# Half the contraction of six mean and variance products moved to VectorE, under a new order list, in a fused cross-attention and RWKV kernel

## The chip, the cores and the metric

One core of one Trainium2 chip. The metric is the device time of one execution in microseconds, the median of several runs. The profiled execution is one more run, taken with the hardware profiler.

## The reference

Two layers run one after the other on 64 sequences of 64 tokens with 256 features. The first is cross-attention with 16 heads over the context and the tokens together, with a residual, an RMS norm and an MLP with a hidden width of 1024. The second is an RWKV block: a layer norm, a shift by one token, five learned mixes, a recurrence per head over the tokens, a norm per head, a gate, an output product, a second layer norm and a channel mix. The six places that matter here are means over features:

```python
def rmsnorm(x, w):
    var = jnp.mean(jnp.square(x), axis=-1, keepdims=True)
    return x * jax.lax.rsqrt(var + EPS) * w
def _ln(x, w, b):                      # twice: ln1 and ln2
    m = jnp.mean(x, axis=-1, keepdims=True)
    v = jnp.mean((x - m) ** 2, axis=-1, keepdims=True)
    return (x - m) * jax.lax.rsqrt(v + EPS) * w + b
# norm per head, after the recurrence
gm = jnp.mean(y, axis=-1, keepdims=True)
gv = jnp.mean((y - gm) ** 2, axis=-1, keepdims=True)
y = ((y - gm) * jax.lax.rsqrt(gv + EPS)).reshape(B, L, C) * gn_w + gn_b
```

The mean of a head is taken out of the weights and the starting state beforehand, so the kernel computes only its variance.

## The kernel before

Features lie on the 128 partitions, in two halves of 128 (`DC = 2`, index `c` or `kc`). The columns of a tile are 512 tokens (`N`): 8 sequences of 64. So there are eight groups of 8 sequences, and everything is done for groups 0 to 7, all in float32.

The work of a group is cut into named steps. `RUN` is one hand-written list of pairs "step:group"; each engine walks the list from the front and issues the steps that it has, so the list is the program order of every engine and of the queue of transfers on SyncE. Steps of three groups stand mixed in it: the attention and MLP of group g, the first part of the RWKV block of group g-1, its end and the channel mix of g-2 or g-1. The order also decides which of the eight PSUM banks a product gets: the list is read once, and a bank is taken that comes free first by the places in the list.

The steps around the change, in the order of a group:
- attention: `q`, `k0`, `k1`, `v0`, `v1`, then four chunks of `score`, `max` (VectorE), `exp` (ScalarE), `recip` (VectorE), `pnorm` (GpSimd), `probT`, `pv`; `out`, and `resid` on VectorE;
- RMS norm: `rsq` (ScalarE squares the residual), `rms` (TensorE), `inv_rms` (ScalarE), `norm` (VectorE); then `mlp1_0` to `mlp1_3`, `mlp2_0`, `mlp2_1`, and `x1_0`, `x1_1` on VectorE;
- ln1: `ln1_mean` (TensorE), `ln1_cent` (VectorE), `ln1_sq` (ScalarE), `ln1_var` (TensorE), `ln1_rstd` (ScalarE), `ln1_norm` (VectorE), `ln1_out`, `ln1_shift`; then `maa1`, the mixes `mix0`, `mix1`, `mixg`, the projections `rk`, `rv`, `rr`, `rg`, `dec`, `decay`;
- the recurrence in eight parts: `spread0` to `spread7` (SyncE copies v from SBUF to SBUF, repeated over partitions, into two buffers), `kv0` to `kv7` (GpSimd), `scan` and `read` (VectorE), and a fold for every two parts, `wkv0` to `wkv3` (TensorE);
- the head norm: `gn_sq`, `gvar`, `gn_rstd`, `gn_norm`, `gn_out`, `gate`, `wo`, `x2`; ln2: `ln2_mean`, `ln2_cent`, `ln2_sq`, `ln2_var`, `ln2_rstd`, `ln2_norm`, `ln2_out`, `ln2_shift`; the channel mix `fr`, `fk`, `fv`, `x3`.

The queue on SyncE holds the `spread` steps and the loads and stores: `load_keys` (tokens and mask of the next group), `load_resid` (x of the group after, which waits for `x3` of three groups before it), `next_state`, `store`. It issues in order and stands at the first step whose wait is not met.

Each of the six means is a product with a constant 128 x 128 matrix, which sums over partitions and gives the mean on all of them. The two halves of the features are two matmuls added up in PSUM (`mean_of`, line 568; its matmul is line 570); a float32 matmul shows in the trace as two instructions, so one `mean_of` is four rows of line 570. All dense projections go through the helper at line 475. A group takes six of them: `rms`, `ln1_mean`, `ln1_var`, `gvar`, `ln2_mean`, `ln2_var`. Semaphores carry a count per group (`PER`), and `at(name, g, k)` is the k-th count of group g.

Of the kernel before, what the change touches and what calls it, by code (L numbers as in the profile page):

```python
# [12 lines left out]
DC = D // P  # L13
# [46 lines left out]
for _n, _w in C_PARTS:  # L60
# [18 lines left out]
    mask_ready=1, qx_ready=2, kT_ready=4, v_ready=4, max_ready=16, sum_ready=16, recip_ready=16, prob_ready=16,  # L79
# [48 lines left out]
for _i in range(HC):  # L128
# [144 lines left out]
def bass_attention_rwkv_kernel(nc, tokens, xres_in, mask_in, state_in, weights, vectors, consts, out):  # L273
    with ExitStack() as ctx:
# [32 lines left out]
        x = sb("x", [P, 3, DC, N])  # L307
# [164 lines left out]
        def _(pe):  # L472
# [95 lines left out]
            def mean_of(t, src, weight=None):  # L568
                for kc in range(DC):
                    mm = nc.tensor.matmul(t[:, :], const("mean") if weight is None else weight, src[:, kc, :],  # L570
                                          start=(kc == 0), stop=(kc == DC - 1))
# [828 lines left out]
```

## Time and profile before

| | |
|---|---|
| median of three runs | 1172.51 us (1171.08 to 1174.08) |
| the profiled execution | 1174.72 us, of which the span from the first to the last instruction is 1172.9 us |
| mean granted clock of TensorE in it | 0.938 of full speed |
| TensorE busy | 1007.5 us (86%), 5128 matmul instructions |
| VectorE busy | 738.3 us (63%), 1014 instructions |
| ScalarE busy | 607.1 us (52%), 1677 instructions |
| GpSimd busy | 413.7 us (35%), 292 instructions |

Times in rows are microseconds from the start of the span unless a row says ns. PE is TensorE, DVE is VectorE, ACT is ScalarE, POOL is GpSimd, SPq the queue of SyncE. "Idle before, releaser" is how long the engine stood before an instruction and what it was waiting for. A tile's name is that of the program (`bank` is a PSUM bank, `st` a part of the recurrence, `vb` the repeated v, `sq_t`, `x`, `ring`, `attn` are what the means are taken of).

### The profile page before, as it was taken

The page shows a single profiled execution, that of the slowest core. Times are in us where ns is not written, and L with a number is a line of the kernel's source. Part 1 is how long each engine was busy: PE and PEld are TensorE (multiplying, and loading weights), DVE is VectorE, ACT ScalarE, POOL GpSimd, SP SyncE. Part 2 cuts the span into 40 slices and gives each one's busy share as a digit, 9 for nine tenths or more (in the row PEclk, how much of TensorE's full clock was granted, in tenths as well). Part 3 has the DMA queues.
Part 4 walks back from the last instruction along what each step waited for, and adds up shares of the span by engine and source line. Part 5 has one row for each costly group of instructions (what it writes and reads, how often), then busy time and mean ns, then how long its engine had stood idle before and what let it go on. Part 6 is the DMA issues. An engine that isn't in the chain of part 4 may idle for free. (4 is left out here: it accounts for less than half of the span.)

```text
span 1172.9 us, 14661 instructions
## 1 busy us (share of the span) xinstructions
PE 1007.5 (86%) x5128; PEld 495.2 (42%) x5128; DVE 738.3 (63%) x1014; ACT 607.1 (52%) x1677; POOL 413.7 (35%) x292
## 2 busy tenths in 40 slices
PE   6789899989997998979998999889898797788255
PEld 3645454544444443545345444444445443233011
DVE  1422558866696577766677586567657567657842
ACT  2844754587328744486427835288337862035022
POOL 0411373345232542236322642237132362225300
PEclk9899899999899999989999999999999898889667
DMA  7100145203541054113441055112450044206600
GB/s 296 53 1 0 46 72 72 65 1 47 83 54 46 1 75 73 23 40 55 60 68 64 3 73 88 24 42 39 54 90 2 1 58 53 36 1 89 91 0 18
DMA packets 28185, 60.38 MB, mean 51 GB/s; under 512 B 2928, under 2 KB 4048, under 8 KB 27728
## 3 DMA queue, kind: packets, MB, share of 16 engines
q1 hardware_dynamic: 28112, 59.45, 28.8%
q8 instruction: 41, 0.67, 0.2%
q14 instruction: 32, 0.26, 0.1%
HBM read 21.69 MB, written 4.19 MB: 22 GB/s over the span
## 5 line engine op out<-in xcount | busy, mean ns | idle before, releaser
L1322 POOL TENSOR_TENSOR st<-vb,k_sb 128x1008 f32<-128x1008 f32 x64 | 155.8, 2445 | 316.1 <-DMA vb<-v_sb 196.4
L1199 DVE TENSOR_TENSOR_SCAN st<-wsh,st 128x512 f32<-128x512 f32 x128 | 195.2, 1568 | 69.7 <-POOL st L1322 69.5
L1290 POOL TENSOR_TENSOR work<-work,precip 128x512 f32<-128x512 f32 x128 | 130.7, 1041 | 289.5 <-DVE precip L1063 289.4
L804 ACT ACTIVATE work<-bank,nmax 128x128 f32<-128x128 f32 x512 | 179.6, 410 | 88.2 <-DVE nmax L1054 73.0
L804 ACT ACTIVATION_READ_ACCUMULATOR work<-bank,nmax 128x1 f32 x512 | 128.1, 250 | 0.0
L1300 POOL TENSOR_TENSOR ring<-ring,xa 128x512 f32<-128x512 f32 x80 | 99.3, 1271 | 75.4 <-DVE ring L1135 71.1
L475 PE MATMUL bank<-ring,wt 128*128 128x512 f32 x256 | 115.9, 599 | 2.0 <-POOL ring L1300 1.8
L475 PE MATMUL bank<-kT,wt 128*128 128x512 f32 x256 | 114.8, 602 | 1.6 <-DVE y L1166 1.4
L594 PE MATMUL bank<-work,wt 128*128 128x512 f32 x256 | 113.5, 598 | 0.0
L1054 DVE TENSOR_REDUCE nmax<-bank 128x4 f32<-128x512 f32 x128 | 79.3, 681 | 38.3 <-PE bank L531 38.3
L475 PE MATMUL bank<-h,wt 128*128 128x512 f32 x192 | 90.4, 618 | 2.9 <-DVE y L1160 1.6
L1210 DVE TENSOR_TENSOR st<-st,r_sb 128x1024 f32<-128x1024 f32 x64 | 90.6, 1426 | 0.4
L705 PE MATMUL bank<-st,con 128*32 128x512 f32 x256 | 39.7, 695 | 48.9 <-DVE st L1210 48.9
L839 ACT ACTIVATE work<-bank,cols 128x512 f32<-128x512 f32 x64 | 42.6, 690 | 73.2 <-PE bank L475 73.1
L770 ACT ACT_TABLE_LOAD x60 | 77.0, 1283 | 1.1
L475 PEld LDWEIGHTS bank<-kT,wt 128*128 128x128 f32 x256 | 48.2, 192 | 68.1 <-issue 61.5
L543 PE MATMUL bank<-con,work 128*128 128x128 f32 x512 | 68.3, 282 | 10.0 <-ACT work L804 5.0
L815 ACT ACTIVATE work<-bank 128x512 f32<-128x512 f32 x128 | 66.8, 608 | 16.9 <-PE bank L543 16.8
L594 PEld LDWEIGHTS bank<-work,wt 128*128 128x128 f32 x256 | 48.5, 191 | 63.6 <-issue 61.7
L1063 DVE RECIPROCAL precip<-psums 128x4 f32<-128x4 f32 x128 | 20.6, 172 | 85.9 <-ACT work L804 85.8
L475 PEld LDWEIGHTS bank<-ring,wt 128*128 128x128 f32 x256 | 47.0, 190 | 59.9 <-issue 55.2
L543 PEld LDWEIGHTS bank<-con,work 128*128 128x128 f32 x512 | 58.3, 144 | 27.8 <-POOL work L1290 18.3
(120 smaller groups left out, 1468.9 us busy)
## 6 DMA issues: line engine op xcount, KB each, us to landing
vb<-v_sb SPq DMA_DIRECT2D x128, 256.0 KB, 6.2
h<-in_tokens SPq DMA_DIRECT2D x8, 1024.0 KB, 5.5
x<-in_xres SPq DMA_DIRECT2D x8, 512.0 KB, 8.1
result<-xr SPq DMA_DIRECT2D x8, 512.0 KB, 7.6
wt<-in_weights SPq DMA_DIRECT2D x1, 2656.0 KB, 20.3
mask_i<-in_mask SPq DMA_DIRECT2D x8, 256.0 KB, 5.6
wt<-in_weights SPq DMA_DIRECT2D x1, 2048.0 KB, 14.7
wt<-in_weights SPq DMA_DIRECT2D x1, 1024.0 KB, 7.5
```

The costliest lines, as they stand in the source:

```text
L475: mm = nc.tensor.matmul(out_tile, weight[:, kc, c * P:(c + 1) * P], moving(kc), start=(kc == 0), stop=(kc == chunks - 1))
L543: mm = nc.tensor.transpose(tile(f"probT{ch}{r}", g)[:, i * P:(i + 1) * P], prob[:, r, i, :], const("ident"))
L594: mm = nc.tensor.matmul(tile(f"mlp{c}", g)[:, :], w("mlp2", HC)[:, kc, c * P:(c + 1) * P], hid[:, kc, :], start=(kc == 0), stop=(kc == HC ...
L770: nc.scalar.preload_act_table_set(name)
L804: e = nc.scalar.activation(prob[:, r, i, :], tile(f"score{ch}{r}", g)[:, i * KEYS:(i + 1) * KEYS], ACT.Exp, bias=nmax[:, ch % 2, r, i:i + ...
L815: nc.scalar.activation(probT[:, r, :, :].rearrange("p i q -> p (i q)"), tile(f"probT{ch}{r}", g)[:, :], ACT.Copy).then_inc(s["probT_ready" ...
L1054: nc.vector.tensor_reduce(nmax[:, ch % 2, r, :], tile(f"score{ch}{r}", g)[:, :].rearrange("p (i k) -> p i k", k=KEYS), AX.X, ALU.max, nega ...
L1199: scan = nc.vector.tensor_tensor_scan(part(g, n)[:, j, :], wsh[:, c, :, :].rearrange("p b t -> p (b t)"), part(g, n)[:, j, :], 0.0, ALU.mu ...
L1210: nc.vector.tensor_tensor(part(g, n), part(g, n), both(r_sb[:, c, :]), ALU.mult).then_inc(s["rs_ready"], 1)
L1290: nc.gpsimd.tensor_tensor(prob[:, r, :, :], prob[:, r, :, :], precip[:, ch % 2, r, :].unsqueeze(2).broadcast_to([P, CB * DC, KEYS]), ALU.m ...
L1300: nc.gpsimd.tensor_tensor(y, y, xa[:, c, :, 1:T + 1], ALU.add).then_inc(s[f"mixed_{m}"], 1)
L1322: nc.gpsimd.tensor_tensor(part(g, n).rearrange("p j (b t) -> p j b t", b=GB)[:, :, :, 1:T], spread[:, :, :, 0:T - 1], k_of, ALU.mult).then ...
```

## The change

Six steps are new on VectorE: `rsq_sum`, `x1_sum`, `sq1_sum`, `ysq_sum`, `x2_sum`, `sq2_sum`. Each adds the two halves of the features, 128 x 512 to 128 x 512, and `mean_of` takes the sum in one matmul instead of two. Four of them add in place, into the first half of the squares; the sums of x go into `t03` and `rstd_t`, which are free at that time. Six semaphores are new, and each product waits for its sum instead of for its input. The whole list `RUN` is another one: the 1448 old steps in a new order, with the 48 new ones among them. The `spread` steps of a group stand out of the order of their numbers in 15 places of the old list and in 4 of the new one.

```diff
 RUN = [(int(g), n) for n, g in (x.split(":") for x in (
...
-    "rr_out:6 fr_tanh:5 s0_centre:7 read0:6 scan2:6 fk_sq:5 inv_rms:7 rg_tanh:6 read1:6 wkv0:6 norm:7 r_u_k:6 "
...
+    "seed0:3 x1_sum:3 max0:4 exp0:4 ln1_sq:3 gn_sq:2 wkv3:2 v1:4 score1:4 probT0:4 ln1_cent:3 recip0:4 add_y1:2 "
+    "pnorm0:4 v1_out:4 sq1_sum:3 store:1 ysq_sum:2 max1:4 ln1_norm:3 pv0_out:4 recip1:4 gn_norm:2 max2:4 gate:2 "
...
             def mean_of(t, src, weight=None):
-                for kc in range(DC):
-                    mm = nc.tensor.matmul(t[:, :], const("mean") if weight is None else weight, src[:, kc, :],
-                                          start=(kc == 0), stop=(kc == DC - 1))
-                return mm
+                return nc.tensor.matmul(t[:, :], const("mean") if weight is None else weight, src, start=True, stop=True)
 
             def rms_mm(g):
-                pe.wait_ge(s["rsq_ready"], at("rsq_ready", g, 1))
+                pe.wait_ge(s["rsum_ready"], at("rsum_ready", g, 1))
                 free(pe, "rms", g)
-                mean_of(tile("rms", g), rsq).then_inc(s["rms_full"], 1)
+                mean_of(tile("rms", g), rsq[:, 0, :]).then_inc(s["rms_full"], 1)
...
             def ln1_mean(g):
-                pe.wait_ge(s["x1_ready"], at("x1_ready", g, 2))
+                pe.wait_ge(s["x1sum_ready"], at("x1sum_ready", g, 1))
                 hold(pe, "w_loaded2", 16)
                 free(pe, "mean1", g)
-                mean_of(tile("mean1", g), x[:, g % 3]).then_inc(s["mean1_full"], 1)
+                mean_of(tile("mean1", g), t03[:, :]).then_inc(s["mean1_full"], 1)
...
+            def rsq_sum(g):
+                dve.wait_ge(s["rsq_ready"], at("rsq_ready", g, 1))
+                nc.vector.tensor_tensor(rsq[:, 0, :], rsq[:, 0, :], rsq[:, 1, :], ALU.add).then_inc(s["rsum_ready"], 1)
+
+            def x1_sum(g):
+                dve.wait_ge(s["x1_ready"], at("x1_ready", g, 2))
+                hold(dve, "m_full", at("m_full", g - 1, 8))
+                nc.vector.tensor_tensor(t03[:, :], x[:, g % 3, 0, :], x[:, g % 3, 1, :], ALU.add).then_inc(s["x1sum_ready"], 1)
...
+            def x2_sum(g):
+                dve.wait_ge(s["x2_ready"], at("x2_ready", g, 2))
+                dve.wait_ge(s["yn_ready"], at("yn_ready", g, 1))
+                nc.vector.tensor_tensor(rstd_t[:, :], x[:, g % 3, 0, :], x[:, g % 3, 1, :], ALU.add).then_inc(s["x2sum_ready"], 1)
...
```

`ln1_var`, `gvar`, `ln2_mean` and `ln2_var` change in the same way as the two products shown, and `sq1_sum`, `ysq_sum` and `sq2_sum` are like `rsq_sum`.

## Rows read from the trace of the kernel before

**Rows 1.** The page, busy us and share of each engine, instructions.

```profile
PE 1007.5 (86%) x5128; PEld 495.2 (42%) x5128; DVE 738.3 (63%) x1014; ACT 607.1 (52%) x1677; POOL 413.7 (35%) x292
```

**Rows 2.** Busy time by stretch: us, PE, PEld, DVE, ACT, POOL, PEclk, DMA, GB/s.

```profile
75.00:960.00 885.00, 816.98 (x4367) 408.85 (x4366) 581.09 (x813) 512.06 (x1441) 339.19 (x243) 0.97 0.28 46
960.00:1040.00 80.00, 61.69 (x153) 23.67 (x155) 52.94 (x52) 22.57 (x32) 22.15 (x10) 0.85 0.31 41
1040.00:1173.00 133.00, 76.51 (x192) 28.65 (x184) 78.79 (x81) 32.02 (x49) 35.54 (x20) 0.77 0.28 44
```

**Rows 3.** The same: softmax stretches (one, sum of six), stretches between (one, sum of five).

```profile
490.00:524.00 34.00, 27.96 (x248) 16.48 (x246) 19.94 (x42) 32.47 (x122) 12.45 (x13) 0.90 0.12 40
sum 204.00, PE 174.16 PEld 102.89 DVE 125.64 ACT 189.99 POOL 73.56; mean PE 29.03 PEld 17.15 DVE 20.94 ACT 31.67 POOL 12.26
...
524.00:621.00 97.00, 94.42 (x395) 43.94 (x396) 68.72 (x85) 41.37 (x88) 38.55 (x24) 1.00 0.39 56
sum 493.00, PE 468.42 PEld 217.60 DVE 349.02 ACT 219.81 POOL 193.76; mean PE 93.68 PEld 43.52 DVE 69.80 ACT 43.96 POOL 38.75
```

**Rows 4.** Line 570 alone in the softmax stretches, first and last: us, PE, PEld.

```profile
224.00:258.00 34.00, 6.92 (x15) 2.30 (x13) 0.95 0.12 40
...
887.00:921.00 34.00, 6.23 (x14) 2.27 (x14) 0.95 0.01 1
```

**Rows 5.** The chain that ended last, in order of time: start, us, what.

```profile
1018.00 3.10 PE bank L570 x4
...
1023.50 3.58 PE bank L570 x4
...
1032.32 3.78 PE bank L570 x4
...
1122.37 0.04 issue
1122.41 3.80 PE bank L570 x4
...
1138.26 2.00 PE bank L570 x4
...
1142.64 3.27 PE bank L570 x4
```

**Rows 6.** Timeline, late transfer of v and the folds: start, us, engine, line.

```profile
708.40 0.58 SPq L411 DMA_DIRECT2D x<-in_xres  x1
...
720.85 4.61 POOL L1322 TENSOR_TENSOR st<-vb,k_sb 128x1008 f32<-128x1008 f32 x2 [18.54 <-DMA vb<-v_sb]
...
736.90 1.86 PE L705 MATMUL bank<-st,con 128*32 128x512 f32 x8 [4.89 <-DVE st L1210]
...
978.10 1.94 PE L705 MATMUL bank<-st,con 128*32 128x512 f32 x8 [5.90 <-DVE st L1210]
...
1016.07 1.94 PE L705 MATMUL bank<-st,con 128*32 128x512 f32 x8 [5.79 <-DVE st L1210]
```

**Rows 7.** Timeline of TensorE, a dense stream (mlp2).

```profile
871.26 14.00 PE L594 MATMUL bank<-work,wt 128*128 128x512 f32 x32
```

**Rows 8.** By line, VectorE: count, ns min/median/max, first and last start, shape.

```profile
L1122 DVE TENSOR_TENSOR sx<-xa x16: 674/681/692, 131.5 to 1032.0; 128x512 f32<-128x512 f32 x16
L1248 DVE TENSOR_TENSOR sx<-xa x16: 677/692/1667, 275.8 to 1150.8; 128x512 f32<-128x512 f32 x16
...
L1199 DVE TENSOR_TENSOR_SCAN st<-wsh,st x128: 1190/1209/3344, 169.1 to 1116.1; 128x512 f32<-128x512 f32 x128
```

**Rows 9.** Busy time by stretch again, one stretch of scans.

```profile
425.00:450.00 25.00, 21.41 (x54) 8.38 (x53) 24.92 (x27) 10.63 (x14) 10.43 (x5) 1.00 0.33 44
```

**Rows 10.** Waits of the transfer queue: who for whom, us in total, times, longest.

```profile
SPq L411 <- DVE xr L1268: 16.0, 1, 16.0
```

**Rows 11.** Timeline of TensorE around maa1 of groups 3 and 6.

```profile
513.39 1.93 PE L557 MATMUL bank<-work,v_tok 128*32 128x128 f32 x32 [3.92 <-ACT work L804]
515.26 3.62 PE L615 MATMUL bank<-ring,wt 128*128 128x512 f32 x4
...
915.76 1.88 PE L615 MATMUL bank<-ring,wt 128*128 128x512 f32 x4
```

More of the change, by code:

```diff
@@ L78 @@
     bonus_full=1, folded=4, gvar_full=1, wo_full=2, mean2_full=1, var2_full=1, fr_full=2, fk_full=2, fv_full=2,
-    mask_ready=1, qx_ready=2, kT_ready=4, v_ready=4, max_ready=16, sum_ready=16, recip_ready=16, prob_ready=16,
+    mask_ready=1, rsum_ready=1, x1sum_ready=1, sq1sum_ready=1, ysum_ready=1, x2sum_ready=1, sq2sum_ready=1, qx_ready=2, kT_ready=4, v_ready=4, max_ready=16, sum_ready=16, recip_ready=16, prob_ready=16,
     probT_ready=16, pv_half=4, attn_ready=4, resid_ready=2, rsq_ready=1, rms_ln=1, rms_ready=1, norm_ready=1, hid_ready=8, x1_ready=2,
@@ L599, in ln1_mean @@
             def ln1_mean(g):
-                pe.wait_ge(s["x1_ready"], at("x1_ready", g, 2))
+                pe.wait_ge(s["x1sum_ready"], at("x1sum_ready", g, 1))
                 hold(pe, "w_loaded2", 16)
                 free(pe, "mean1", g)
-                mean_of(tile("mean1", g), x[:, g % 3]).then_inc(s["mean1_full"], 1)
+                mean_of(tile("mean1", g), t03[:, :]).then_inc(s["mean1_full"], 1)
             def ln1_var(g):
-                pe.wait_ge(s["sq1_ready"], at("sq1_ready", g, 1))
+                pe.wait_ge(s["sq1sum_ready"], at("sq1sum_ready", g, 1))
                 free(pe, "var1", g)
-                mean_of(tile("var1", g), ring[:, SLOT["sq"]]).then_inc(s["var1_full"], 1)
+                mean_of(tile("var1", g), ring[:, SLOT["sq"], 0, :]).then_inc(s["var1_full"], 1)
             def maa1(g):
@@ L710, in gvar @@
             def gvar(g):
-                pe.wait_ge(s["ysq_ready"], at("ysq_ready", g, 1))
+                pe.wait_ge(s["ysum_ready"], at("ysum_ready", g, 1))
                 free(pe, "gvar", g)
-                mean_of(tile("gvar", g), sq_t, const("head_mean")).then_inc(s["gvar_full"], 1)
+                mean_of(tile("gvar", g), sq_t[:, 0, :], const("head_mean")).then_inc(s["gvar_full"], 1)
             def wo(g):
@@ L721, in ln2_mean @@
             def ln2_mean(g):
-                pe.wait_ge(s["x2_ready"], at("x2_ready", g, 2))
+                pe.wait_ge(s["x2sum_ready"], at("x2sum_ready", g, 1))
                 free(pe, "mean2", g)
-                mean_of(tile("mean2", g), x[:, g % 3]).then_inc(s["mean2_full"], 1)
+                mean_of(tile("mean2", g), rstd_t[:, :]).then_inc(s["mean2_full"], 1)
             def ln2_var(g):
-                pe.wait_ge(s["sq2_ready"], at("sq2_ready", g, 1))
+                pe.wait_ge(s["sq2sum_ready"], at("sq2sum_ready", g, 1))
                 free(pe, "var2", g)
-                mean_of(tile("var2", g), sq_t).then_inc(s["var2_full"], 1)
+                mean_of(tile("var2", g), sq_t[:, 0, :]).then_inc(s["var2_full"], 1)
             def fr(g):
@@ L1088, in out_resid, with sq1_sum, ysq_sum, sq2_sum @@
                                                    in1=x[:, g % 3, c, :], op0=ALU.add, op1=ALU.add).then_inc(s["resid_ready"], 1)
+            def rsq_sum(g):
[5 more added lines that the diff above has]
+                nc.vector.tensor_tensor(t03[:, :], x[:, g % 3, 0, :], x[:, g % 3, 1, :], ALU.add).then_inc(s["x1sum_ready"], 1)
+            def sq1_sum(g):
+                dve.wait_ge(s["sq1_ready"], at("sq1_ready", g, 1))
+                sq = ring[:, SLOT["sq"]]
+                nc.vector.tensor_tensor(sq[:, 0, :], sq[:, 0, :], sq[:, 1, :], ALU.add).then_inc(s["sq1sum_ready"], 1)
+            def ysq_sum(g):
+                dve.wait_ge(s["ysq_ready"], at("ysq_ready", g, 1))
+                nc.vector.tensor_tensor(sq_t[:, 0, :], sq_t[:, 0, :], sq_t[:, 1, :], ALU.add).then_inc(s["ysum_ready"], 1)
+            def x2_sum(g):
+                dve.wait_ge(s["x2_ready"], at("x2_ready", g, 2))
+                dve.wait_ge(s["yn_ready"], at("yn_ready", g, 1))
+                nc.vector.tensor_tensor(rstd_t[:, :], x[:, g % 3, 0, :], x[:, g % 3, 1, :], ALU.add).then_inc(s["x2sum_ready"], 1)
+            def sq2_sum(g):
+                dve.wait_ge(s["sq2_ready"], at("sq2_ready", g, 1))
+                nc.vector.tensor_tensor(sq_t[:, 0, :], sq_t[:, 0, :], sq_t[:, 1, :], ALU.add).then_inc(s["sq2sum_ready"], 1)
             def rms_norm(g):
@@ L1274, in _ @@
                      "gn_norm": gn_norm, "gate": gate, "x2": wo, "ln2_cent": ln2_cent,
-                     "ln2_norm": ln2_norm, "ln2_shift": ln2_shift, "x3": fv}
+                     "ln2_norm": ln2_norm, "ln2_shift": ln2_shift, "rsq_sum": rsq_sum, "x1_sum": x1_sum, "sq1_sum": sq1_sum,
+                     "ysq_sum": ysq_sum, "x2_sum": x2_sum, "sq2_sum": sq2_sum, "x3": fv}
             for ch in range(NCH):
```

229 rows, old and new, of the table RUN are left out of this document.

## The prediction, made before the changed kernel was run

> **What bounds the kernel now.** I read the profiled execution from the whole to the part. On the page TensorE has most work, 1007.5 of 1172.9 us [rows 1]. Then the busy times by stretch [rows 2]: from 75 to 960 us TensorE works 817.0 of 885 us, so in the body of the run it is the engine to beat; from 960 us on it works 138.2 of 213 us and waits on others. So one microsecond off TensorE is worth about a microsecond in the body, and at the end only what the chain gains.
>
> Next the body, in two kinds of stretch [rows 3]. Six times (groups 2 to 7) there are some 34 us in which ScalarE takes the exponentials of a group and, between them, the squares and roots of the two norms. There ScalarE works 190.0 of 204 us, TensorE 174.2: the idle 29.8 us of TensorE, 5.0 a stretch, say that ScalarE sets the pace. In the five stretches between, TensorE works 468.4 of 493 us and ScalarE is half idle: there TensorE sets it.
>
> Then, where the products to be halved lie [rows 4]. Each mean or variance is four TensorE instructions (two halves, each in two passes). The six ScalarE-paced stretches hold 80 of them by their six rows (first and last are shown), that is 20 products: of ln1_mean, ln1_var and gvar nearly all, of ln2_mean the earliest. Of the 48 products of the program, 9 lie after 960 us (rms of group 7, the means and variances of ln1 of group 7, ln2 of groups 6 and 7, gvar of 6 and 7), one (rms of group 0) before 75 us, so 18 lie in the TensorE-paced part of the body.
>
> Last, the end: the chain of waits [rows 5] passes six of these products, and three rows show TensorE waiting on the scans because a transfer of v came late [rows 6].
>
> **The change part by part.**
>
> *Halved products.* In a dense stream 32 passes take 14.00 us [rows 7], 0.4375 us each, so a product that loses one half loses two passes, 0.875 us.
> - TensorE-paced body: 18 x 0.875 = **-15.7 us**. Its cover is 95% busy, so I count all of it.
> - ScalarE-paced stretches: 20 x 0.875 = 17.5 us of TensorE work leaves stretches that already have 29.8 us idle. If ScalarE's sequence keeps its length, nothing is gained; if TensorE's leftover work moves up into the hole, all of it. The new order does move some up: wo of groups 1 and 2 now stands ahead of maa1 of the group after it, and mix0 of six groups (of one before) ahead of probT2 of the next. ScalarE's own idle there is 14 us, not zero, so some waits do run through TensorE. Bounds 0 and -17.5; I take the middle, **-8.7 us**.
> - The end: the six products on the chain take 3.10 + 3.58 + 3.78 + 3.80 + 2.00 + 3.27 = 19.5 us [rows 5], most of them at half clock, so half of that, 9.8 us, goes. Each gets a sum ahead of it: 0.68 us [rows 8] and one more hand-over of 0.04 us [rows 5], 0.72 together, times six is 4.3. Net **-5.4 us**. The two products off this chain and both early and late rms (whose sum takes back 0.72 of 0.875) I cost at nothing.
>
> *Added sums.* 48 adds of 128x512 with both operands in SBUF; nearest row: the shift of ln1, same shape, same operand places, 681 ns [rows 8]. That is 32.7 us of VectorE, which works 738.3 us and has 435 idle [rows 1]. Hidden in the softmax stretches; least hidden in the scan stretch, where VectorE works 24.92 of 25 us [rows 9] and where the sums of rsq and x1 stand. 16 x 0.68 = 10.9 us there delay the reads that the folds wait for, but TensorE has other products queued between; I charge about a third, **+4 us**. Bounds: 0, and all 48 on the path, +32.7. In VectorE's queue, behind the sum of rsq (which waits for ScalarE's square) stand scans and reads; in all groups but the first a scan, a read or a seed is put between residual and sum, which covers the square, except where ScalarE first does the tanh of the gate. The waits that the x1 and x2 sums add (on the mixing products of the group before, on the norm of the heads) are for work long done; they cost nothing.
>
> *The contention of the adds.* The same kind of add a second time in the file has median 692 and longest 1667 ns; a scan, 1209 and 3344 [rows 8]. The longest ones run beside a GpSimd product. So a sum may cost 0.68 to 1.67 us, and by the scan's rows up to 2.1 us more than alone. The Trainium skill (GPSIMD Engine Reference, section 8, Key points) says that GpSimd shares its SBUF interfaces with VectorE and contends with vector instructions that have two SBUF inputs; the adds are such, and this trace agrees. I keep the clean price for the sum, since five of the six sums fall where GpSimd is mostly idle, and use the other for a rival.
>
> *The order list.* Before, 15 times a v transfer is queued ahead of one with a lower number, in the new list 4 times; between the first and last v transfer of a group there are 7 loads or stores before, 9 after. A v transfer queued late shows: the x load of 708.40 us stands ahead of a pair of them, the GpSimd product waits 18.54 us for the data, and TensorE 4.89 us for the fold; twice more it waits 5.90 and 5.79 us [rows 6]. That load itself had stood 16.0 us for x3 of an earlier group [rows 10]. In the new list that x load stands early in group 5, its x3 long done, but loads of x now stand inside groups 2 (twice) and 3. Bounds: all three gaps gone, -16.6 us, or as much again, +16.6. Straighter numbering speaks for the gain; I take half, **-8 us**. Each list also shifts PSUM banks and ScalarE's order; I find no product in the new order with clearly less work ahead of it than its producer needs, and cost that at nothing. If that cover is missing, it shows as in the no-gain rivals.
>
> Sum: -15.7 - 8.7 - 5.4 + 4 - 8 = -33.8 us, against the profiled span of 1172.9 us, 1139.1. The three runs have their median at 1172.5, the profiled execution with its ends took 1174.7, so the span stands for the median: forecast **1139 us**, its own bounds 1125 to 1152.
>
> **The rivals.**
> - *All of it*: the ScalarE-paced stretches give their full 17.5, the late transfers go, VectorE hides every sum: -15.7 - 17.5 - 5.4 - 16.6 = -55.2, 1118 us. For it: TensorE is 92% busy in the body [rows 2]. Against: ScalarE's 93% in the stretches.
> - *The hole in the softmax*: ScalarE keeps its pace, and the longer idle lets TensorE's clock fall once more in each stretch. After the wait of 3.92 us, the four passes of maa1 take 3.62 us, elsewhere 1.88 [rows 11], 1.74 lost; the granted clock of that stretch is 0.90, of the next one 1.00 [rows 3]. -33.8 + 8.7 + 6 x 1.74 = -14.7, 1158 us. The Trainium skill (TensorE: Matmul & The Clock Gate, Part 1) says that the throttled state is the default and activity releases it; the trace agrees, half rate after an idle stretch, and by that rule less work in a half-idle stretch is no gain.
> - *The list does not do what it says*: the loads inside groups 2, 3 and 5 hold up v transfers, and the gaps double: -33.8 + 8 + 16.6 = -9.2, 1164 us.
> - *Slower*: VectorE becomes the bound in the scan stretch. All 48 sums lie on the path, 34.6 us with hand-overs, and the 8 of rsq, which run beside the kv products, pay 2.0 us more each (the scan's 3344 less 1209 ns, rounded down), 16 us: 50.6, against 42.0 of halved products and 4.5 more for those at half clock, +4.1, 1177 us. It decides from where a sum costs more on the path than the 0.875 us it saves; one that meets GpSimd does. For it: VectorE's full windows. Against: in the stretches between, VectorE works 349.0 of 493 us [rows 3].
>
> **How the numbers follow.** Forecast 0.42, all of it 0.12, the hole 0.18, the list 0.11, slower 0.12; 0.05 is left for no change. A measurement of this kernel tells 0.3%, 3.5 us, from nothing: faster 0.83, same 0.05, slower 0.12. The range takes in the forecast's bounds, the hole and the list and most of all-of-it: 1112 to 1166.
>
> **What would show it.** TensorE instructions 5128 to 5032, its busy time down 42 to 50 us; VectorE 48 more, about 33 us busier. In the ScalarE-paced stretches TensorE's idle rises above 5.0 us where nothing moved up, and their length stays near 34 us. The stretches between shrink by some 2.6 us each. The chain's six products take about half. GpSimd's wait for v, 18.54 us at its longest, falls. The forecast is wrong if the softmax stretches grow longer, if idle ahead of the folds grows, or if the sums take much over 0.7 us on average.

## The result, and the profile after

The changed kernel takes 1111.7 us against 1173.2 us: a ratio of 0.948 (95% interval 0.946 to 0.950), 61.5 us less. The forecast was 1139 us, its range 1112 to 1166: the time fell 1.8 times as far as forecast (61.5 us against 33.8) and lies 0.3 us below the range.

The page of the changed kernel, busy time by engine (answers to [rows 1]):

```profile
PE 960.7 (87%) x5032; PEld 476.4 (43%) x5032; DVE 799.1 (72%) x1062; ACT 610.1 (55%) x1677; POOL 422.6 (38%) x292
```

TensorE has 96 instructions and 46.8 us less. That this lies inside the 42 to 50 us forecast is luck: the new list alone, the first experiment below, takes 20.1 us off with all 5128 instructions left (1007.5 to 987.4), and the halved products with their sums 26.7. Its idle time fell too, from 165.4 to 149.8 us (span less busy). VectorE is 60.8 us busier, not 33.

Busy time by stretch, cut where the kernel before was cut: ahead of the rms product of the last group, and a little ahead of the output product of the last group but one (answers to [rows 2]):

```profile
75.00:928.00 853.00, 788.10 (x4293) 397.27 (x4291) 639.36 (x860) 512.45 (x1442) 356.17 (x247) 0.97 0.31 50
928.00:976.00 48.00, 41.84 (x116) 16.04 (x116) 44.65 (x44) 16.25 (x22) 13.46 (x5) 1.00 0.31 45
976.00:1110.50 134.50, 75.59 (x194) 27.97 (x194) 88.96 (x91) 39.82 (x59) 36.40 (x20) 0.75 0.27 39
```

The body lost 32 us (885 to 853). So did the 80 us behind it, now 48, with 37 TensorE instructions fewer (153 to 116), since the new list does part of that work elsewhere: TensorE's idle time there fell from 18.3 to 6.2 us and its granted clock rose from 0.85 to 1.00. The end stayed as long as it was (133, now 134.5).

The six softmax stretches, one and the sum (answers to [rows 3]):

```profile
468.50:502.50 34.00, 26.36 (x235) 15.40 (x235) 24.46 (x50) 30.39 (x118) 12.72 (x13) 0.95 0.18 55
...
sum 204.00, PE 159.82 PEld 92.73 DVE 148.34 ACT 177.23 POOL 67.11; mean PE 26.64 PEld 15.46 DVE 24.72 ACT 29.54 POOL 11.19
```

Here TensorE is idle for 44.2 of 204 us, before for 29.8: the hole that a rival spoke of did open. Under the new list alone, in six stretches of 34 us where ScalarE works most, it is 32.8 us:

```profile
sum 204.00, PE 171.20 PEld 98.01 DVE 131.74 ACT 184.47 POOL 71.71; mean PE 28.53 PEld 16.34 DVE 21.96 ACT 30.74 POOL 11.95
```

So most of the rise came with the halved products and their sums, not with the list.

The waits for the recurrence, waiter and releaser, us in total, times, longest: first the kernel before, then the changed one.

```profile
POOL st L1322 <- DMA vb<-v_sb: 196.4, 28, 21.2
POOL st L1322 <- PE bank L705: 101.0, 14, 12.4
DVE st L1199 <- POOL st L1322: 69.5, 16, 7.1
PE bank L705 <- DVE st L1210: 48.9, 10, 10.6
```

```profile
POOL st L1351 <- PE bank L706: 188.5, 18, 19.3
POOL st L1351 <- DMA vb<-v_sb: 65.1, 17, 12.0
PE bank L706 <- DVE st L1238: 32.9, 8, 9.4
DVE st L1227 <- POOL st L1351: 5.1, 2, 2.9
```

GpSimd's wait for v fell by 131 us; it now waits for TensorE to free the buffers instead. VectorE's wait for GpSimd is all but gone.

### The profile page after: what moved, and what is told of

The parts are those of the page before. It is cut to its first block and busy times, and to the rows that moved or that the text cites. A ratio compares the mean times of both kernels' runs of the same rounds, so it can differ in the third digit from the quotient of the medians.

```text
span 1110.5 us, 14545 instructions
## 1 busy us (share of the span) xinstructions
PE 960.7 (87%) x5032; PEld 476.4 (43%) x5032; DVE 799.1 (72%) x1062; ACT 610.1 (55%) x1677; POOL 422.6 (38%) x292
## 5 line engine op out<-in xcount | busy, mean ns | idle before, releaser
L1351 POOL TENSOR_TENSOR st<-vb,k_sb 128x1008 f32<-128x1008 f32 x64 | 162.9, 2555 | 277.0 <-PE bank L706 188.5
L1227 DVE TENSOR_TENSOR_SCAN st<-wsh,st 128x512 f32<-128x512 f32 x128 | 191.1, 1537 | 6.1 <-POOL st L1351 5.1
L1238 DVE TENSOR_TENSOR st<-st,r_sb 128x1024 f32<-128x1024 f32 x64 | 98.7, 1554 | 0.5
L547 PE MATMUL bank<-con,work 128*128 128x128 f32 x512 | 77.2, 299 | 18.8 <-POOL work L1319 13.2
L547 PEld LDWEIGHTS bank<-con,work 128*128 128x128 f32 x512 | 61.6, 152 | 43.7 <-POOL work L1319 31.5
L595 PEld LDWEIGHTS bank<-work,wt 128*128 128x128 f32 x256 | 48.1, 190 | 62.5 <-issue 62.5
L479 PE MATMUL bank<-xr,wt 128*128 128x512 f32 x128 | 60.5, 617 | 11.6 <-DVE xr L1281 7.5
```

Of the source, the lines that this page charges most:

```text
L479: mm = nc.tensor.matmul(out_tile, weight[:, kc, c * P:(c + 1) * P], moving(kc), start=(kc == 0), stop=(kc == chunks - 1))
L547: mm = nc.tensor.transpose(tile(f"probT{ch}{r}", g)[:, i * P:(i + 1) * P], prob[:, r, i, :], const("ident"))
L595: mm = nc.tensor.matmul(tile(f"mlp{c}", g)[:, :], w("mlp2", HC)[:, kc, c * P:(c + 1) * P], hid[:, kc, :], start=(kc == 0), stop=(kc == HC ...
L1227: scan = nc.vector.tensor_tensor_scan(part(g, n)[:, j, :], wsh[:, c, :, :].rearrange("p b t -> p (b t)"), part(g, n)[:, j, :], 0.0, ALU.mu ...
L1238: nc.vector.tensor_tensor(part(g, n), part(g, n), both(r_sb[:, c, :]), ALU.mult).then_inc(s["rs_ready"], 1)
L1351: nc.gpsimd.tensor_tensor(part(g, n).rearrange("p j (b t) -> p j b t", b=GB)[:, :, :, 1:T], spread[:, :, :, 0:T - 1], k_of, ALU.mult).then ...
```

## The experiments

Times are medians; each ratio is to the kernel before on the same chip, with its 95% interval. The clock is TensorE's mean granted clock in the profiled execution.

| kernel | us | ratio | clock |
|---|---|---|---|
| changed kernel | 1111.7 | 0.948 (0.946 to 0.950) | 0.942 |
| new list, two halves, no sums | 1125.5 | 0.958 (0.954 to 0.961) | 0.959 |
| old list with sums | 1195.0 | 1.017 (1.014 to 1.020) | 0.919 |
| new list, one half, no sums | 1102.9 | 0.940 (0.936 to 0.943) | 0.949 |
| changed, old queue | 1145.5 | 0.975 (0.971 to 0.978) | 0.932 |
| before, copies in number order | 1127.6 | 0.959 (0.956 to 0.962) | 0.953 |
| changed, old queue, number order | 1120.9 | 0.954 (0.952 to 0.956) | 0.941 |
| new list, no sums, old queue | 1155.1 | 0.983 (0.981 to 0.985) | 0.946 |
| changed, last 4 pairs in order | 1109.8 | 0.945 (0.943 to 0.947) | 0.942 |
| sums for ln1, gvar only | 1121.0 | 0.955 (0.953 to 0.957) | 0.951 |
| sums for rms, ln2 only | 1110.3 | 0.947 (0.944 to 0.949) | 0.956 |
| old list, sums, number order | 1156.1 | 0.985 (0.983 to 0.988) | 0.938 |
| rms, ln2 only, 4 pairs in order | 1110.4 | 0.946 (0.944 to 0.949) | 0.960 |

### The list alone, and the sums alone

The list without the sums (the list's part is an excerpt of VectorE's order):

```diff
-                return nc.tensor.matmul(t[:, :], const("mean") if weight is None else weight, src, start=True, stop=True)
+                for kc in range(DC):
+                    mm = nc.tensor.matmul(t[:, :], const("mean") if weight is None else weight, src[:, kc, :],
+                                          start=(kc == 0), stop=(kc == DC - 1))
+                return mm
...
-ln1_cent:4 seed0:4 add_y1:3 v1_out:5 ysq_sum:3 max1:5 seed1:4 sq1_sum:4
+ln1_cent:4 seed0:4 add_y1:3 v1_out:5 max1:5 seed1:4
```

> The new list without the sums: the 48 sum steps are struck from it and each mean takes its two halves in two matmuls again, as in the kernel before. Theory A (the products): TensorE's 46.8 us less busy time is worth its full size and the list only the 15.6 us of idle that went, so this kernel takes 1173 - 15 = 1158 us, give or take 5. Theory B (the list): the better order is what closed the gaps, and the halved products were hidden in the ScalarE-paced softmax stretches as forecast, so the list gives 61 less 29 to 33, that is 1138 to 1145 us here.

1125.5 us: the list alone gives 48.7 of the 61.5 us, more than theory B asked for; theory A is out.

The sums under the old list (VectorE's part of it, an excerpt):

```diff
-add_y1:3 seed1:4 max1:5 recip1:5 pv0_out:5
+sq1_sum:4 add_y1:3 seed1:4 max1:5 ysq_sum:3 recip1:5 pv0_out:5
```

> The old list with the sums: every sum is put into VectorE's old order ahead of the first step that started, in the trace of before, after the sum's input was ready; everything else, the queue of transfers too, keeps its old order. Theory A (the products): 1173 - 46 = 1127 us, with up to 5 more for sums that stand badly. Theory B (the list): only what the TensorE-paced stretches and the end give, 15.7 + 5.4 to 10, so 1147 to 1152 us. Rival of both, VectorE as the bound: 1170 or more.

1195.0 us, slower than both theories had it, and not because VectorE is the bound: it works 65% of the span. By line, TensorE's mean products in the kernel before, and here: out<-in, shape, count | busy, mean ns | idle time ahead of them, and its releasers.

```profile
L570 PE MATMUL bank<-sq_t,con 128*128 128x512 f32 x64 | 36.2, 693 | 9.5 <-ACT sq_t L930 6.1 <-ACT sq_t L949 2.6 <-DVE ring L1135 0.5
L570 PE MATMUL bank<-x,con 128*128 128x512 f32 x64 | 32.6, 633 | 2.1 <-DVE x L1098 1.3 <-DVE x L1230 0.8
L570 PE MATMUL bank<-ring,con 128*128 128x512 f32 x32 | 17.2, 665 | 2.8 <-ACT ring L846 2.8
L570 PE MATMUL bank<-attn,con 128*128 128x512 f32 x32 | 15.3, 600 | 3.5 <-ACT attn L822 3.5
```

```profile
L575 PE MATMUL bank<-sq_t,con 128*128 128x512 f32 x32 | 20.7, 734 | 18.8 <-DVE sq_t L1109 9.8 <-DVE sq_t L1118 7.8 <-DVE ring L1165 1.0
L575 PE MATMUL bank<-t,con 128*128 128x512 f32 x16 | 10.9, 771 | 11.2 <-DVE t L1100 11.2
L575 PE MATMUL bank<-ring,con 128*128 128x512 f32 x16 | 10.5, 742 | 8.8 <-DVE ring L1105 8.8
L575 PE MATMUL bank<-attn,con 128*128 128x512 f32 x16 | 9.6, 687 | 10.3 <-DVE attn L1095 10.3
L575 PE MATMUL bank<-rstd_t,con 128*128 128x512 f32 x16 | 8.8, 632 | 4.3 <-DVE rstd_t L1114 4.3
```

The products themselves fall from 101.3 to 60.5 us, not quite to half (50.7). But TensorE waits 53.4 us ahead of them, before 17.9, and the granted clock falls from 0.938 to 0.919, so that all of TensorE's work is only 21.7 us less (1007.5 to 985.8).

### The sums' own price

```diff
-                pe.wait_ge(s["x1sum_ready"], at("x1sum_ready", g, 1))
+                pe.wait_ge(s["x1_ready"], at("x1_ready", g, 2))
...
-                mean_of(tile("mean1", g), t03[:, :]).then_inc(s["mean1_full"], 1)
+                mean_of(tile("mean1", g), x[:, g % 3, 0, :]).then_inc(s["mean1_full"], 1)
```

> The new list with one-half products and no sums at all: the second half of the features is left out of all six means, VectorE does what it did before. It prices the 48 adds by themselves. If they are hidden but for the end, where three or four lie on the chain at about 0.72 us: 1112 - 3 = 1109 us. If they cost what I charged (4 and 4.3 us): 1103 us. If VectorE is the bound (32.7 us of adds and more on the path): 1080 us or less.

This kernel leaves the second half of the features out of all six means, so its output is not the reference's; it is there for its time alone.

1102.9 us. Under the new list the 48 sums cost 8.8 us, near the 8.3 I had charged (4 and 4.3). And halving by itself gives 22.6 us (1125.5 to 1102.9), where the passes are worth 42. The rest is given back without any sum to wait for: between the two profiled executions the products' rows fall by 43.1 us (95.9 to 52.8), but TensorE's other matmuls grow by 9.5 and its idle time by 11.9 (132.1 to 144.0).

### The order of the transfers

The changed kernel with the old order on the queue of SyncE (copies around group 4, an excerpt):

```diff
-load_keys:5 spread1:4 spread0:4 spread2:4 next_state:4 spread3:4 spread5:4 spread4:4 spread6:4 spread7:4 load_keys:6
+load_resid:4 spread1:4 spread0:4 next_state:4 spread2:4 spread3:4 load_resid:5 spread5:4 spread4:4 spread6:4 spread7:4
```

> The changed kernel with the queue of transfers (copies of v, loads, stores) in the old order, each engine's list otherwise the new one. If the order of transfers is what closed the gaps ahead of the folds (4.89, 5.90 and 5.79 us before), GpSimd's wait for v goes back from 65 towards 196 us, and 8 to 16 us are lost: 1120 to 1128 us. If the order of the compute engines did it, 1112 us within 3, and GpSimd's waits only change their name.

1145.5 us: the queue is worth 33.8 us, more than expected, and GpSimd's wait for v is back at 164.3 us. What in it? The kernel before, with the numbers put in order and nothing else:

```diff
-load_resid:4 spread1:4 spread0:4 next_state:4 spread2:4 spread3:4 load_resid:5 spread5:4 spread4:4 spread6:4 spread7:4
+load_resid:4 spread0:4 spread1:4 next_state:4 spread2:4 spread3:4 load_resid:5 spread4:4 spread5:4 spread6:4 spread7:4
```

> The kernel before, with one edit: in the queue of transfers the eight copies of v of each group are put in the order of their numbers, in the places that the copies had; loads and stores keep their places, every other engine its list. Copy n waits until GpSimd has used the buffer of copy n-2, so a copy queued ahead of the one with the number below keeps that one from being fetched early. Theory A (numbering): these 15 inverted pairs are the late transfers; GpSimd's wait for v falls from 196 us to under 100 and the kernel to 1135 to 1150 us. Theory B (loads in the way): the loads and stores between the copies make them late, so 1166 us or more. My forecast's term for the whole matter was 8 us, its bound 16.6, that is 1157 at the least.

1127.6 us: an edit of the queue alone gives 47.2 us (1174.8 on that chip), nearly as much as the whole new list without sums (48.7). Timelines of the place of [rows 6], first before, then with the numbers in order (SPq: copies; POOL: products; idle time and releaser in brackets):

```profile
709.08 19.64 SPq L458 DMA_DIRECT2D vb<-v_sb  x8
...
730.19 3.07 POOL L1322 TENSOR_TENSOR st<-vb,k_sb 128x1008 f32<-128x1008 f32 x1 [4.73 <-DMA vb<-v_sb]
738.90 2.33 POOL L1322 TENSOR_TENSOR st<-vb,k_sb 128x1008 f32<-128x1008 f32 x1 [5.64 <-PE bank L705]
```

```profile
691.56 0.58 SPq L413 DMA_DIRECT2D x<-in_xres  x1
692.24 15.75 SPq L460 DMA_DIRECT2D vb<-v_sb  x8
...
699.41 2.33 POOL L1324 TENSOR_TENSOR st<-vb,k_sb 128x1008 f32<-128x1008 f32 x1 [12.75 <-DMA vb<-v_sb]
703.74 3.00 POOL L1324 TENSOR_TENSOR st<-vb,k_sb 128x1008 f32<-128x1008 f32 x1 [2.00 <-DMA vb<-v_sb]
708.75 2.47 POOL L1324 TENSOR_TENSOR st<-vb,k_sb 128x1008 f32<-128x1008 f32 x1 [2.02 <-DMA vb<-v_sb]
...
715.82 1.06 PE L707 MATMUL bank<-st,con 128*32 128x512 f32 x8 [0.65 <-DVE st L1212]
...
717.04 2.32 POOL L1324 TENSOR_TENSOR st<-vb,k_sb 128x1008 f32<-128x1008 f32 x1 [5.82 <-PE bank L707]
```

Copy 5 waits until product 3 has used the buffer that it fills; copy 4, whose buffer is free earlier, is queued behind it. Here the x load has held up both. With copy 5 first, copy 4 is the second to land, so product 4 starts 11.8 us after the pair is first issued (709.08 to 720.85 [rows 6]), in order of number 7.2 (692.24 to 699.41); products 4 and 5 run back to back, and copy 6, which takes the buffer of 4, goes that much later. From the first copy to the end of product 7 it took 32.2 us, in order of number 27.1: 5 us, the size of TensorE's wait of 4.89 us at the fold, which is now 0.65.

In the last group a pair costs time with no load near it. Copy 4 is queued ahead of copy 3, and before, on the chain that ended last, it is issued (SPq) when product 2 has ended; product 3 follows only when both have landed:

```profile
1075.66 3.22 POOL st L1322
...
1078.94 0.54 SPq L458
...
1081.96 7.99 DMA vb<-v_sb
...
1090.12 2.32 POOL st L1322
```

With the numbers in order, the same products 2 and 3:

```profile
1034.71 3.26 POOL L1324 TENSOR_TENSOR st<-vb,k_sb 128x1008 f32<-128x1008 f32 x1
1041.56 3.00 POOL L1324 TENSOR_TENSOR st<-vb,k_sb 128x1008 f32<-128x1008 f32 x1 [3.58 <-PE bank L707]
```

From start to start 14.5 us became 6.9, and product 3 no longer waits for v.

The x load stands where it stood. Its wait, and those for v and at the folds, in the straightened kernel:

```profile
SPq L413 <- DVE xr L1270: 17.4, 1, 17.4
```

```profile
POOL st L1324 <- DMA vb<-v_sb: 59.5, 23, 12.7
DVE st L1201 <- POOL st L1324: 18.3, 9, 3.5
PE bank L707 <- DVE st L1212: 31.3, 8, 9.4
```

The load still waits 17.4 us, before 16.0 [rows 10], and TensorE no longer pays for it. All waits at the folds fall by 17.6 us (48.9 to 31.3); the three that I had set as the bound fall from 16.6 to 2.1 (0.65, 1.49 and none). But TensorE's idle time falls by 29.3 (165.4 to 136.1), and its busy time by 16.9 for the same 5128 instructions:

```profile
PE 990.6 (88%) x5128; PEld 489.0 (43%) x5128; DVE 751.0 (67%) x1014; ACT 605.8 (54%) x1677; POOL 418.3 (37%) x292
```

The rest of the numbering, in two more kernels: the old queue under the changed kernel with its copies in order, and the changed kernel with its own last four pairs in order.

```diff
-spread1:4 spread0:4 spread2:4 next_state:4 spread3:4 spread5:4 spread4:4 spread6:4 spread7:4
+spread0:4 spread1:4 spread2:4 next_state:4 spread3:4 spread4:4 spread5:4 spread6:4 spread7:4
```

> The changed kernel with the old order of the queue as in the run before this (1145.5 us), but the copies of v of each group in the order of their numbers. Theory A (numbering): almost all of the 33.8 us come back, 1112 to 1118 us. Theory B (loads in the way): 1135 us or more.

> The changed kernel with its last 4 inverted pairs of copies put in order of number too. Theory A at the price of 33.8 us for the 11 pairs that went, 3 us each: 1100 us, better than both kernels. If these four stand where GpSimd was waiting for the folds anyway (its wait for PE is 188 us now, for v 65): 1112 us within 3.

1120.9 us: numbering gives back 24.7 of the 33.8 us; 9.2 are left for where copies, loads and stores stand among each other. The last four pairs are worth nothing that can be measured (1109.8 us), although GpSimd's wait for v falls again, from 65.1 to 33.9 us: its wait for TensorE rises from 188.5 to 224.8.

The fourth corner, the new compute order with the old queue and no sums (the queue's diff as above):

> The new list without the sums (two halves in each mean, 1125.5 us), with the queue of transfers in the old order. It splits the list's 48.7 us into the queue and the order of the compute engines. If the parts add as in the changed kernel, where the old queue cost 33.8 us: 1159 us, and 15 us are the compute order's. If TensorE, with 42 us more to do, covers the late copies: 1140 us or less.

1155.1 us: here the queue gives 29.5 us and the compute order 19.7 (from 1174.8). Once the numbers are in order, the rest of the new list (the compute order and the other places in its queue) has 2.0 us left to give (1127.6 to 1125.5), which is within the noise. The new queue under the old compute order was not tried.

### Which products pay, and what the compute order is for

```diff
-                pe.wait_ge(s["rsum_ready"], at("rsum_ready", g, 1))
+                pe.wait_ge(s["rsq_ready"], at("rsq_ready", g, 1))
...
-                mean_of(tile("rms", g), rsq[:, 0, :]).then_inc(s["rms_full"], 1)
+                mean_of2(tile("rms", g), rsq).then_inc(s["rms_full"], 1)
```

`mean_of2` is the old function with two halves; the steps of the sums in question leave the list.

> The new list with half of the change: ln1_mean, ln1_var and gvar take one half of their sums, rms, ln2_mean and ln2_var two halves without sums. The three halved ones stand in the softmax stretches, where I forecast that ScalarE sets the pace. Between this run and the next one lies the split of the 13.8 us that sums and halved products gain together under the new list (1125.5 to 1111.7). By my terms (half of 17.5, 4.2 of the end, half of the 4 for sums): -11, so 1114 to 1115 us, while the body gives -15. Theory C (each product that TensorE must wait for gives its halving back as idle time ahead of it): little here, 1120 to 1126 us.

> The other half: rms, ln2_mean and ln2_var take one half of their sums, ln1_mean, ln1_var and gvar two halves without sums. These three stand mostly in the TensorE-paced part. By my terms (15.7 less the part of ln1 and gvar in it, 1.2 of the end, half of the 4 for sums): -11 to -15, so 1111 to 1115 us. Theory C: most of the 13.8 us, 1112 to 1116 us, since here TensorE has other work ahead of the products.

1121.0 and 1110.3 us, against 1125.5 without and 1111.7 with all sums. The sums of rms and ln2 give 15.2 us (13.0 by the ratios), those of ln1 and gvar 4.5 alone (3.2, not clear of the noise) and nothing on top of the others (1.4 us the other way, within the noise). That is what theory C had for ln1 and gvar; my terms had 11 us for them.

Last, the sums under the old list again, with the copies in order, and the combination of the two edits that came out level:

```diff
-spread1:4 spread0:4 next_state:4 spread2:4 spread3:4 load_resid:5 spread5:4 spread4:4
+spread0:4 spread1:4 next_state:4 spread2:4 spread3:4 load_resid:5 spread4:4 spread5:4
```

> The old list with the sums as in the run that gave 1195.0 us, and the copies of v in the order of their numbers as in the run that gave 1127.6 us. It tells why sums with halved products lost 20.7 us under the old list and won 13.8 under the new one. Theory D (place of the products): in the old order of TensorE each mean stands right where its input came ready, so TensorE waits out every sum; the loss of some 20 us stays, 1143 to 1153 us, and what the new order of the compute engines does is to put other work ahead of the means. Theory E (late copies): the sums lost because VectorE was already late behind GpSimd; with the copies in time they win here too, 1112 to 1120 us.

> The changed kernel with its last 4 inverted pairs of copies put in order and only three of the six means halved: rms, ln2_mean and ln2_var by a sum, ln1_mean, ln1_var and gvar by two halves without sums. Each of the two edits alone came out level with the changed kernel or a little under it (1109.8 and 1110.3 us against 1111.7). If the small gains are real and add: 1107 to 1109 us. If they are noise: 1110 to 1112 us.

1156.1 us: even with the copies in time, the sums lose 28.5 us under the old compute order (1127.6 to 1156.1), so theory E is out. Two of TensorE's lines there, those with the longest waits:

```profile
L575 PE MATMUL bank<-sq_t,con 128*128 128x512 f32 x32 | 22.4, 788 | 18.5 <-DVE sq_t L1109 9.6 <-DVE sq_t L1118 7.8 <-DVE ring L1165 1.0
...
L575 PE MATMUL bank<-t,con 128*128 128x512 f32 x16 | 9.7, 693 | 14.5 <-DVE t L1100 14.5
```

And all five of the changed kernel (answers to [rows 4]):

```profile
L573 PE MATMUL bank<-sq_t,con 128*128 128x512 f32 x32 | 20.1, 713 | 8.4 <-DVE sq_t L1107 5.2 <-DVE sq_t L1116 3.1
L573 PE MATMUL bank<-ring,con 128*128 128x512 f32 x16 | 9.7, 690 | 2.6 <-ACT work L805 1.8 <-DVE ring L1103 0.7
L573 PE MATMUL bank<-rstd_t,con 128*128 128x512 f32 x16 | 8.9, 641 | 2.4 <-DVE rstd_t L1112 1.5 <-DVE ring L1163 0.7
L573 PE MATMUL bank<-t,con 128*128 128x512 f32 x16 | 8.7, 625 | 1.3 <-DVE t L1098 1.3
L573 PE MATMUL bank<-attn,con 128*128 128x512 f32 x16 | 8.5, 610 | 0.4 <-DVE y L1188 0.2
```

With all five lines, 56.3 us of waiting ahead of the means against 15.1. The kernels are 44.4 us apart, but their queues differ too. Two pairs of kernels with the sums differ in the compute order alone: with the old queue in order of number it gives 35.2 us (1156.1 to 1120.9), with the old queue as it was 49.5 (1195.0 to 1145.5). In the first pair the waits ahead of the means fall from 56.3 to 14.7 us, and TensorE's whole idle time falls by 28.5 (183.4 to 154.9), nearly all of the 30.8 us between the two profiled executions. So the new compute order is what lets the sums pay: it has other TensorE work ahead of the means while VectorE adds. I chose the sums' places in the old list from its trace and left the products where they were; that no other placing would do is not shown. The combined kernel, 1110.4 us, is level with the changed one; no kernel here that takes its means over all features beats it by more than the noise.

## Why the prediction was wrong, point by point

- **The order list, -8 us: the step that failed.** It gave 48.7 us; the numbering alone, under the old list, gave 47.2. I read the rows of [rows 6] and [rows 10] as one chain, from the x load's 16.0 us to the fold; the straightened kernel keeps that wait (17.4 us) and loses the gap (4.89 to 0.65), so the cause was the pair behind the load. I counted the inverted pairs (15 and 4), but did not follow what one does: both products then wait for both copies, and the second buffer hides nothing. And the bound of 16.6 us held only the waits right ahead of three folds. Most of it did go (14.4 us, 17.6 over all folds), but 11.7 us of other idle time went with it, and 16.9 us of busy time, as the granted clock rose from 0.938 to 0.953; the fold of [rows 6] itself took 1.86 us and takes 1.06.
- **Halved products in the TensorE-paced body, -15.7 us: held, as far as it was measured.** Halving rms and ln2 gave 13.0 to 15.2 us, with their share of the end and the cost of their sums, where I had expected 11 to 15. The body by itself was not timed.
- **Softmax stretches, -8.7 us: mis-sized.** The products of ln1 and gvar, nearly all of these 20, gave nothing on top of the rest, the bound at nought. From the list alone to the changed kernel TensorE's idle time there rose by 11.4 us (32.8 to 44.2) where 17.5 us were taken out, as the rival of the hole had it, and the granted clock of the six stretches fell from a mean of 0.958 to 0.897 (before: 29.8 us and 0.925). The Trainium skill (TensorE: Matmul & The Clock Gate, Part 1) has the throttled state as the default that activity releases; these rows agree. Over the whole span, again from the list alone to the changed kernel, the products' rows fall by 40.0 us (95.9 to 55.9), but TensorE's other matmuls grow by 13.3 us and its idle time by 17.7: 9.0 us are left between the two profiled executions, 13.8 between the medians.
- **Added sums, +4 us and 4.3 at the end: right in sum (8.8), by luck.** I had not checked that the list puts other work ahead of the products. The price holds for the new compute order alone; in the old one the sums cost more than the halving gives.
- **The end: too much.** The last three means of the chain that ended last, with their sums (start, us, what):

```profile
1061.92 0.70 DVE sq_t L1107
...
1062.67 2.09 PE bank L573 x2
...
1076.33 0.70 DVE rstd_t L1112
...
1077.08 1.14 PE bank L573 x2
...
1080.58 0.70 DVE sq_t L1116
...
1081.33 2.09 PE bank L573 x2
```

  9.07 us of products [rows 5] became 5.32, and three sums with hand-overs of 0.04 took 2.22: net 1.5 us, where my step gives 2.4 for these three. The other three are no longer on the chain.
- **The rivals.** The slower one (VectorE as the bound) did not come: VectorE works 72% of the span, and leaving the sums out gains 8.8 us, not the 50.6 that the rival charged. Its sign can still be had, 1195.0 us, but by another mechanism, TensorE's wait for each sum. The loads inside groups did wait (loads of x 19.5 us in two waits), but GpSimd's wait for v fell to 65.1 us all the same. "All of it" was nearest in time (1118 us) with the wrong terms: it had 17.5 us of softmax that did not come, and 16.6 us of late transfers where 48.7 came with the list.
- **The range missed by 0.3 us, and that is luck too.** The list gave 40.7 us more than its term; halving and sums together, forecast at -25.8 us, gave -13.8 (1125.5 to 1111.7), 12.0 us less of a gain. The two misses have opposite signs.

With what was measured, the sum is -48.7 (list) - 22.6 (halving) + 8.8 (sums) = -62.5 us. It ends at the changed kernel by construction, as each step starts from the kernel of the one before; the 1.0 us to the measured -61.5 is the kernel before, timed twice (1174.2 and 1173.2 us).

## What to carry to other kernels

Where a queue of transfers feeds two buffers, look at each pair that is queued out of its number: the early one waits for a buffer and holds up the other, and the loss shows in every engine behind it: the queue's own wait for GpSimd's products fell by 46.5 us in the straightened kernel (257.7 to 211.2), GpSimd's for v by 136.9. A wait at the end of such a chain bounds only itself: work that follows at a lower granted clock is paid too. A sum moved to another engine is cheap only if the product that needs it has other work ahead of it in its own queue; move the product with it.

## What the runs showed that I had not expected

The six kinds of sums differ on VectorE (by line, x8 each):

```profile
L1116 DVE TENSOR_TENSOR sq_t<-sq_t 128x512 f32<-128x512 f32 x8 | 9.1, 1132 | 1.1 <-ACT sq_t L950 1.1
...
L1098 DVE TENSOR_TENSOR t<-x 128x512 f32<-128x512 f32 x8 | 5.5, 691 | 0.2
```

The sum of ln2's squares takes 1132 ns, that of x1 691 ns, as the shift did [rows 8]; all 48 take 38.1 us, where 681 ns each give 32.7. Seven of the eight sums of ln2's squares run beside a GpSimd add of the mixes, six of them in 1010 to 1686 ns, the seventh in 682; the eighth, after GpSimd's last work, takes 691. The other 22.7 us by which VectorE became busier are not sums: with the list alone it is 18.1 us busier already (756.4 against 738.3) with the same instructions. The Trainium skill (GPSIMD Engine Reference, section 8, Key points) has GpSimd contend with vector instructions of two SBUF inputs; six of these eight sums agree by being slowed, the seventh does not. The 18.1 us are not all of that kind. With the list alone the reads of the recurrence, with two inputs, take 9.0 us more (90.6 to 99.6), but 64 small copies of the state, with one input, take 8.9 us more (18.9 to 27.8), and the scans, with two, 4.9 less. In both traces no such copy takes over 0.19 us without a GpSimd product or add beside it; with one, some take up to 2.3. VectorE is 12.7 us busier in the straightened kernel as well (751.0), and only 2.3 with the new compute order on the old queue (740.6): the rise goes with copies of v that come in time. That contention is all of it was not tested alone.
